# One-expert feed-forward: rows gathered slot by slot through an inverted token list, where they were scattered

## Chip, cores and metric

The kernel runs on one core of a Trainium2 chip. The metric is the device time of one execution in microseconds (us). Engines are named as in the profile: PE (matrix products; PEld is its weight load), DVE (vector), ACT (scalar), POOL (GpSimd), and SP, which only issues DMAs.

## What is computed

The reference is a stack of blocks on a tensor of 8 x 512 rows of 128 numbers. The change concerns its one-expert feed-forward, which runs twice, before and after a six-layer windowed attention. Every row is normalised, a product with `gate_w` scores it against 8 experts, and the best expert alone counts:

```
def _L0_ffn_ref(x, gate_w, w1, b1, w2, b2):
    x_flat = x.reshape(-1, D)
    router_probs = jax.nn.softmax(x_flat @ gate_w, axis=-1)
    expert_idx = jnp.argmax(router_probs, axis=-1)
    expert_w = jnp.take_along_axis(router_probs, expert_idx[:, None], axis=1)[:, 0]
    for e in range(NUM_EXPERTS):
        h = jax.nn.gelu(x_flat @ w1[e] + b1[e], approximate=False)
        y = h @ w2[e] + b2[e]
        out = out + jnp.where(expert_idx == e, expert_w, 0.0)[:, None] * y
...
x = x + 0.5 * _L0_ffn_ref(_layernorm(x, axis=-1), ...)
x = x + _L0_attn_ref(_layernorm(x, axis=-1), ...)
x = x + 0.5 * _L0_ffn_ref(_layernorm(x, axis=-1), ...)
```

After it come causal attention with a two-expert feed-forward, a recurrence, and the causal block again. The change touches none of these.

## The kernel before

The 4096 rows (tokens) lie in SBUF as 32 tiles of 128. The kernel sorts them by expert into 40 slots of 128 rows (`SLOTS = TILES + EXPERTS`), each slot owned by one expert and padded with empty places, so that a slot needs the weights of one expert only.

One use of the stage goes so. DVE normalises rows into `H` and marks each batch of four tiles in `h_ready`; PE turns them and multiplies by the gate (`expert_pre`, L1574); DVE marks the chosen expert (`one_hot`); PE counts the marks with two products (L1593, L1594). DVE's `route` (L2456 on) then works out for each token its place in the 40 slots: `where`, and as an integer `slot_of` (L2483). It goes on, in the same chain of waits, to the expert of each slot (`expert_of`, L2490), and to the bias column of each slot (`b1s`, L2491 to L2497), and only then raises `routed`. All five engines meet at a barrier (`PH_MOE1`, `PH_MOE2`).

After the barrier POOL issues 32 indirect DMAs (L1040), one for each tile, that write the rows of `H` to their places in the DRAM tensor `xs`, which SP had cleared with zeros once (L738). Meanwhile SP reads `expert_of` and loads the weights of the first 8 slots into a ring of eight (`weights`, L753 and L755, 2 x 256 KB a slot). SP then waits for all 32 scatters and brings `xs` back in five DMAs of eight slots each (L769) into `XS`. PE turns a group of four slots (`turn`, L1146), ACT copies it out, and the slots run: up projection (L1613, 16 column blocks a pair of slots), GELU with the slot's bias on ACT (L2039), down projection (L1625) and the second bias (L1627). PE turns groups 0 and 1 before slot 0, and group g + 2 after the last slot of group g. DVE copies each finished group into `XS` (L2505), SP writes it to `ys`, and POOL gathers the rows back in token order (L1054). Weights of slot j are loaded once slot j - 8 is done. While DVE adds the gathered rows to `X` (L2514), the next attention starts.

The order of each engine's work is written by hand; waits are on named semaphores. `chain.link` issues an instruction and waits for its end, `chain.add` issues without the wait. The big scratch `arena` is shared by many tiles: the routing scratch (`before`, `along`, `hits`, `biased` and so on) lies at the same addresses as `XS`.

Of the kernel before, what the change touches and what calls it, by code (L numbers as in the profile page):

```python
# [16 lines left out]
F32 = mybir.dt.float32  # L17
# [7 lines left out]
P = 128  # L25
# [285 lines left out]
class RoutedPhase:  # L311
# [3 lines left out]

    RING = 8
    GROUPS = SLOTS // TPB
    MOVES = GROUPS // 2
    CONSTANTS = 7

    def __init__(self, sem):
        self.cleared = sem("s_cleared")
# [4 lines left out]
        self.scattered = sem("s_scattered")  # L327
        self.x_in = [sem(f"s_x_in{k}") for k in range(self.MOVES)]
# [111 lines left out]
def build(nc, d, out):  # L440
    ctx = ExitStack()
    with ctx:
# [78 lines left out]
        Vx = [take(TPB, HEADS * 32) for _ in range(2)]  # L521
        PT = [take(4 * 512) for _ in range(2)]
# [41 lines left out]
        at[0] = 2 * TILES * P  # L564
# [3 lines left out]
        slots = take(SLOTS)  # L568
# [5 lines left out]
        where = take(TILES)  # L574

# [43 lines left out]
        xs = nc.dram_tensor("xs", [SLOTS * P, P], F32, kind="Internal").ap()  # L619
# [73 lines left out]
        def _(sp):  # L693
# [30 lines left out]
            def load_experts(a):  # L724
# [66 lines left out]
            barrier(sp, PH_LAYERS)  # L791
            barrier(sp, PH_MOE2)
# [60 lines left out]
        def _(pool):  # L853
# [166 lines left out]
            def routing_constants(use):  # L1020

                n = S1.CONSTANTS * use
                pool.memset(before, 1.0).then_inc(S1.consts, 1)
                pool.memset(along, 1.0).then_inc(S1.consts, 1)
                pool.iota(full, pattern=[[P, TILES]], base=0, channel_multiplier=0,
                          allow_small_or_imprecise_dtypes=True).then_inc(S1.consts, 1)
                pool.iota(slots, pattern=[[1, SLOTS]], base=0, channel_multiplier=0,
                          allow_small_or_imprecise_dtypes=True).then_inc(S1.consts, 1)
                pool.iota(lane, pattern=[[0, 8]], base=0, channel_multiplier=1,
                          allow_small_or_imprecise_dtypes=True).then_inc(S1.consts, 1)  # L1030
                pool.wait_ge(S1.consts, n + 5)
# [111 lines left out]
        def _(pe):  # L1143
# [420 lines left out]
            def expert_pre(v0):  # L1564
# [23 lines left out]
                if use < 2:  # L1588
# [6 lines left out]
                        .then_inc(S1.counted, 1)  # L1595

            def routed_experts(use):

                def turn(g):
                    n = S1.group(use, g)  # L1600
                    pe.wait_ge(S1.x_in[g // 2], 16 * (use + 1))
                    if n >= 2:
                        pe.wait_ge(S1.T_ev, n - 1)
                    turn_rows(5 + g % 2, XS[:, TPB * g:TPB * (g + 1), :], S1.T_done)
# [27 lines left out]
                up(0)  # L1632
                for j in range(SLOTS):
# [172 lines left out]
        def _(act):  # L1806
# [216 lines left out]
            def routed_experts(use):  # L2023
# [19 lines left out]
                turned(1)  # L2043
                for j in range(SLOTS):
# [8 lines left out]
            act.wait_ge(S1.routed, 1)  # L2053
# [5 lines left out]
            act.wait_ge(S1.routed, 2)  # L2059
# [111 lines left out]
        def _(dve):  # L2171
# [284 lines left out]
            def route(use):  # L2456
# [26 lines left out]
                chain.link(dve.tensor_copy(slot_of[:], where))  # L2483
# [6 lines left out]
                chain.link(dve.tensor_copy(expert_of[:], owned))  # L2490
# [139 lines left out]

            chain.link(dve.tensor_tensor(pos[:], pos[:], row(arow[:, 1, :]), ALU.add))
            chain.link(dve.tensor_tensor(pos[:], pos[:], row(crow[:, 1, :]), ALU.add))
            routed_experts(0)
# [238 lines left out]
```

## Time and profile before

| | |
|---|---|
| three runs | 5322.42, 5329.07, 5330.49 us; median 5329.07 |
| the profiled execution | 5318.18 us, span 5316.4 us |
| first use, first scatter issued to first turning product | 73.5 to 120.1 us |
| first use, slots in work | 120 to 232 us |
| second use, first scatter to first turning product | 2492.1 to 2538.1 us |
| busy over the span | PE 82%, DVE 62%, ACT 49%, POOL 34% |

In the rows a start time in us comes first, then a duration, then engine, line and operation; `xN` is a count of instructions merged into one row; `[t <-who]` is idle time before it and what ended it. A DMA's row on an engine is the issue alone; its landing comes later. Times below a microsecond given as "ns" are of one instruction.

### The profile page before, as it was taken

What the parts mean: (1) busy time and instruction counts of PE and PEld (TensorE: products, weight loads), DVE (VectorE), ACT (ScalarE), POOL (GpSimd) and SP (SyncE); (2) the same over time, 40 slices, a digit from 0 to 9 for tenths busy, and PEclk for the clock granted to TensorE, in tenths of its full rate; (3) what the DMA queues carried; (4) which work ended last, traced back from release to release, by engine and by line L of the source; (5) the groups of instructions that cost most, each with busy time, mean ns of one, the idle gap of its engine ahead of it and who ended that gap; (6) DMA issues with size and microseconds to landing.
All of it is one profiled execution on the core that took longest, in us unless ns stands there. A gap on an engine that the chain in (4) does not pass through costs nothing.

```text
span 5316.4 us, 114879 instructions
## 1 busy us (share of the span) xinstructions
PE 4368.5 (82%) x42998; PEld 2570.7 (48%) x42998; DVE 3312.7 (62%) x15380; ACT 2603.0 (49%) x5100; POOL 1806.4 (34%) x3712
## 2 busy tenths in 40 slices
PE   2789999999999999982779999777860079999999
PEld 2645555555555555542633446545530034446777
DVE  2187777777777777743057662499999957772111
ACT  1346777777777777751324553444430024553333
POOL 3155666666666666653033220000000022220000
PEclk9879999999999999985978998888875567998999
DMA  4500000000000000001601000010000000000000
GB/s 124 156 11 2 2 12 2 6 8 2 7 7 2 12 2 6 2 2 44 171 12 39 1 1 3 23 26 16 16 17 17 0 12 1 1 1 3 5 5 7
DMA packets 131691, 104.42 MB, mean 20 GB/s; under 512 B 22048, under 2 KB 110400, under 8 KB 131136
## 3 DMA queue, kind: packets, MB, share of 16 engines
q1 hardware_dynamic: 127040, 88.67, 6.1%
q0 software_dynamic: 4096, 8.40, 0.5%
q8 instruction: 342, 5.60, 0.4%
q14 instruction: 213, 1.74, 0.1%
HBM read 74.56 MB, written 22.48 MB: 18 GB/s over the span
## 4 chain that ended last, share of the span: by engine, by line
PE 58%; DVE 21%; POOL 8%; ACT 7%; issue 5%; DMA 1%; SPq 0%; POOLq 0%; DVEq 0%; ACTq 0%; PEldq 0%
PE ps L1698 6%; PE ps L1690 6%; PE ps L1276 5%; PE ps L1316 5%; PE ps L1261 4%; PE ps L1461 4%; PE ps L1473 4%; PE ps L1237 3%; PE ps L1247 3%; DVE arena L2767 3%; DVE arena L2747 2%; PE ps L1502 2%; PE ps L1146 2%; ACT arena L1880 2%; ACT arena L1862 2%
## 5 line engine op out<-in xcount | busy, mean ns | idle before, releaser
L2247 DVE CUSTOM_DVE_ANT_0 arena<-ps,mask_win 128x256 f32<-128x256 f32 (+1 forms) x3072 | 1008.9, 386 | 258.1 <-PE ps L1261 256.6
L1862 ACT ACTIVATE arena<-ps 128x512 f32<-128x512 f32 (+1 forms) x1536 | 752.0, 543 | 564.5 <-PE ps L1276 561.9
L1276 PE MATMUL ps<-arena 32*64 32x384 f32 (+2 forms) x6144 | 744.9, 479 | 74.2 <-ACT arena L1862 73.6
L1261 PE MATMUL ps<-arena 32*64 32x192 f32 (+2 forms) x12288 | 696.7, 324 | 12.7 <-DVE arena L2247 12.3
L1698 PEld LDWEIGHTS ps<-w,arena 128*128 128x128 f32 x4096 | 546.2, 195 | 268.2 <-issue 223.6
L2127 ACT ACTIVATE arena<-ps,eb 128x512 f32<-128x512 f32 x512 | 351.9, 688 | 562.0 <-PE ps L1690 561.9
L2420 DVE CUSTOM_DVE_ANT_0 arena<-ps,mask_cau 128x512 f32<-128x512 f32 (+3 forms) x1024 | 446.5, 487 | 264.1 <-PE ps L1461 261.7
L1979 ACT ACTIVATE arena<-ps 128x512 f32<-128x512 f32 (+2 forms) x768 | 363.3, 526 | 468.7 <-PE ps L1473 468.5
L1698 PE MATMUL ps<-w,arena 128*128 128x128 f32 x4096 | 553.0, 279 | 28.5 <-ACT arena L2127 28.5
L955 POOL TENSOR_SCALAR_AFFINE_SELECT arena<-arena 128x1024 f32<-128x1024 f32 x384 | 420.8, 1096 | 394.7 <-ACT arena L1862 393.0
L1690 PE MATMUL ps<-arena,w 128*128 128x512 f32 x1024 | 534.6, 605 | 0.4
L1473 PE MATMUL ps<-arena 32*128 32x512 f32 (+2 forms) x1536 | 493.7, 630 | 24.6 <-ACT arena L1979 24.6
L1261 PEld LDWEIGHTS ps<-arena 32*64 32x64 f32 x12288 | 380.8, 134 | 269.6 <-DVE arena L2247 94.2
L1461 PE MATMUL ps<-arena 32*128 32x512 f32 (+3 forms) x2048 | 432.4, 522 | 23.1 <-DVE arena L2420 18.8
L1316 PE MATMUL ps<-arena 128*32 128x256 f32 (+1 forms) x6144 | 389.0, 372 | 14.4 <-POOL arena L960 14.4
L1007 POOL TENSOR_SCALAR_AFFINE_SELECT arena<-arena 128x512 f32<-128x512 f32 (+1 forms) x192 | 154.1, 804 | 714.1 <-ACT arena L1979 714.1
L1146 PE MATMUL ps<-ident,arena 128*128 128x128 f32 x912 | 170.2, 318 | 272.9 <-DMA arena<-xs 120.8
L2648 DVE SCALAR_TENSOR_TENSOR X<-ps,C,X 128x128 f32<-128x128 f32 x320 | 90.2, 344 | 470.4 <-PE ps L1698 470.4
L960 POOL TENSOR_SCALAR_AFFINE_SELECT arena<-arena 128x1040 f32<-128x1040 f32 (+1 forms) x384 | 342.9, 893 | 26.3
L920 POOL TENSOR_SCALAR nv<-mv 128x4 f32<-128x4 f32 (+3 forms) x136 | 32.4, 238 | 823.9 <-DVE mv L2184 819.3
L1276 PEld LDWEIGHTS ps<-arena 32*64 32x64 f32 x6144 | 217.9, 133 | 151.0 <-ACT arena L1862 147.1
L1461 PEld LDWEIGHTS ps<-arena 32*128 32x128 f32 x2048 | 195.5, 210 | 188.8 <-issue 85.2
(318 smaller groups left out, 7829.3 us busy)
## 6 DMA issues: line engine op xcount, KB each, us to landing
w<-in_L_w_dram SPq DMA_DIRECT2D x160, 256.0 KB, 3.1
arena<-xs SPq DMA_DIRECT2D x10, 512.0 KB, 6.9
ys<-arena SPq DMA_DIRECT2D x10, 512.0 KB, 4.5
xs<-zero SPq DMA_DIRECT2D x1, 2560.0 KB, 11.2
w<-in_L_w_dram SPq DMA_DIRECT2D x1, 2048.0 KB
scr_k<-arena SPq DMA_DIRECT2D x8, 256.0 KB, 2.3
scr_v<-arena SPq DMA_DIRECT2D x8, 256.0 KB, 2.8
scr_f<-arena SPq DMA_DIRECT2D x8, 256.0 KB, 3.2
```

What stands on the lines that cost most here:

```text
L955: pool.affine_select(out=a, in_=a, compare_op=ALU.is_ge, fill=0.0, base=0, pattern=[[0, 8], [1, P]], channel_multiplier=-1).then_inc(L.mas ...
L1261: m = pe.matmul(ps[64 * h:64 * h + 64, bank, s.at(v) + lo:s.at(v) + hi], Q[p][r][rows, v, q0:q0 + 64], K[p][r][rows, s.k0 + lo:s.k0 + hi], ...
L1276: m = pe.matmul(out[64 * h:64 * h + 64, :, lo:hi], K[p][r][rows, t.k0 + lo:t.k0 + lo + 64], Q[p][r][rows, 0:2, t.q0 + lo:t.q0 + hi], start ...
L1316: x = pe.matmul(ps[32 * g:32 * g + 32, L.SUMS, t.q0:t.q0 + t.w], Vx[p][:, t.block, at:at + 32], PTs[m % L.SLOTS][:, (2 * k + v) * t.w:(2 * ...
L1461: m = pe.matmul(ps[:, g, s.at(v):s.at(v) + s.kw], Q[p][r][rows, v, s.tile * P:(s.tile + 1) * P], K[p][r][rows, s.k0:s.k0 + s.kw], start=Tr ...
L1473: pe.matmul(ps[:, 4 + k % 2, 0:w].rearrange("p (v q) -> p v q", q=t.w), K[p][r][rows, t.k0:t.k0 + P], Q[p][r][rows, t.vs[0]:t.vs[-1] + 1, ...
L1690: pe.matmul(out if use else out.rearrange("p (i t) -> p i t", t=P), E1(e)[:, c * P:(c + 1) * P], rows(g), start=True, stop=True).then_inc( ...
L1698: m = pe.matmul(ps[:, 2 + e % 2, i * P:(i + 1) * P], hid[c % 2][:, i * P:(i + 1) * P], E2(e)[:, c, :], start=(c == 0 and i == 0), stop=(c ...
L1862: act.activation(PTs[m % L.SLOTS][:, k * w:(k + 1) * w], bank[:, 0:w], exp, scale=-1.0)\
L1979: act.activation(PT[i % 2][:, k * w:(k + 1) * w], ps[:, 4 + k % 2, 0:w], exp, scale=-1.0)\
L2247: x = dve.tensor_tensor_reduce(out=seen, in0=bank[:, s.at(v):s.at(v) + s.kw], in1=mask, scale=1.0, scalar=NO_SCORE, op0=ALU.add, op1=ALU.m ...
L2420: m = dve.tensor_tensor_reduce(out=junk[:, g, s.at(v):s.at(v) + s.kw], in0=ps[:, g, s.at(v):s.at(v) + s.kw], in1=mask, scale=1.0, scalar=N ...
```

## The change

`xs` goes. Instead SP writes `H` in plain token order to a DRAM tensor `hs`, one DMA for each batch as soon as `h_ready` says so, ahead of the barrier. POOL then gathers for each of the 40 slots the 128 rows that it holds, straight into `XS`, four gathers to a semaphore, so that PE can turn group g when its own four have landed. For that the kernel needs the inverse of `slot_of`, the token of each place (`token_of`). It is found so: `up_to[p, t, j]` is the number of token (p, t) where its slot is j or later, else 0; `in_tile[p, t, q]` is 1 where the token's place within its slot is q; the sum over tiles of the products `in_tile` transposed by `up_to` (32 products of 128 x 128 by 128 x 40) gives sums over the tokens at place q in slot j or later, and the difference of neighbouring columns is the token itself. `in_tile` is made in four parts (`MARKS`), each marked for PE. The bias columns move behind the barrier, into `tile_biases`, with a semaphore of their own (`biased`) for which PE waits before the first down product and ACT before the first GELU. The routing scratch moves away from `XS`, and two additions on `pos` move from ahead of the slots to behind them.

```
@@ block.sync
-            sp.dma_start(xs.rearrange("(j p) f -> p j f", p=P), zero[:].unsqueeze(1).broadcast_to([P, SLOTS, P]))\
-                .then_inc(S1.cleared, 16)
+            def rows_out(use):
+                for b in range(BATCHES):
+                    sp.wait_ge(h_ready, BATCHES * use + b + 1)
+                    sp.dma_start(hs.rearrange("(t p) f -> p t f", p=P)[:, TPB * b:TPB * (b + 1)], tiles(H, b))\
+                        .then_inc(S1.rows_out, 16)
+            rows_out(0)
             sp.wait_ge(loaded, n[0])
             barrier(sp, PH_MOE1)
...
                 for j in range(S1.RING):
                     weights(j)
-                sp.wait_ge(S1.scattered, 16 * TILES * (use + 1))
-                for k in range(S1.MOVES):
-                    sp.dma_start(XS[:, 8 * k:8 * k + 8], xs.rearrange("(j p) f -> p j f", p=P)[:, 8 * k:8 * k + 8])\
-                        .then_inc(S1.x_in[k], 16)
...
@@ block.gpsimd
+                pool.iota(edges, ...)   pool.iota(place, ...)   pool.iota(number, ...)
             def routed_experts(use):
-                pool.wait_ge(S1.routed, use + 1)
-                pool.wait_ge(S1.cleared, 16)
-                for t in range(TILES):
-                    pool.indirect_dma_start(xs, bass.IndirectOffsetOnAxis(ap=slot_of[:, t:t + 1], axis=0),
-                                            H[:, t, :], None).then_inc(S1.scattered, 16)
-                pool.wait_ge(S1.scattered, 16 * TILES * (use + 1))
+                pool.wait_ge(S1.inverted, use + 1)
+                pool.wait_ge(S1.rows_out, 16 * BATCHES * (use + 1))
+                for j in range(SLOTS):
+                    pool.indirect_dma_start(XS[:, j, :], None, hs,
+                                            bass.IndirectOffsetOnAxis(ap=token_of[:, j:j + 1], axis=0))\
+                        .then_inc(S1.x_in[j // TPB], 16)
@@ block.tensor
+                    for t in range(TILES):
+                        if t % (TILES // S1.MARKS) == 0:
+                            pe.wait_ge(S1.marked, S1.MARKS * use + t // (TILES // S1.MARKS) + 1)
+                        m = pe.matmul(ps[:, 3, 0:SLOTS], in_tile[:, t, :], up_to[:, t, :], start=(t == 0),
+                                      stop=(t == TILES - 1), skip_group_check=True)
+                    m.then_inc(S1.summed, 1)
...
-                    pe.wait_ge(S1.x_in[g // 2], 16 * (use + 1))
+                    pe.wait_ge(S1.x_in[g], 16 * TPB * (use + 1))
...
                 up(0)
+                pe.wait_ge(S1.biased, use + 1)
@@ block.vector, route
-                chain.link(dve.tensor_copy(slot_of[:], where))
+                chain.add(dve.tensor_copy(slot_of[:], where))
+                by_tile = [P, TILES, SLOTS]
+                chain.link(dve.tensor_tensor(up_to, where.unsqueeze(2).broadcast_to(by_tile),
+                                             edges.unsqueeze(1).broadcast_to(by_tile), ALU.is_ge))
+                chain.link(dve.tensor_reduce(above, up_to, AX_X, ALU.add))
+                chain.add(dve.tensor_tensor(up_to, up_to, number.unsqueeze(2).broadcast_to(by_tile), ALU.mult))
+                chain.link(dve.scalar_tensor_tensor(out=low, in0=above, scalar=-float(P), in1=where, op0=ALU.mult,
+                                                    op1=ALU.add))
+                n = TILES // S1.MARKS
+                for k in range(S1.MARKS):
+                    of = slice(n * k, n * (k + 1))
+                    dve.tensor_tensor(in_tile[:, of], place.unsqueeze(1).broadcast_to([P, n, P]),
+                                      low[:, of].unsqueeze(2).broadcast_to([P, n, P]), ALU.is_equal)\
+                        .then_inc(S1.marked, 1)
                 (hits, owned as before)
-                chain.link(dve.tensor_copy(expert_of[:], owned))
+                dve.tensor_copy(expert_of[:], owned).then_inc(S1.routed, 1)
+                dve.wait_ge(S1.summed, use + 1)
+                chain.link(dve.tensor_copy(total, ps[:, 3, 0:SLOTS]))
+                chain.link(dve.tensor_tensor(total[:, 0:SLOTS - 1], total[:, 0:SLOTS - 1], total[:, 1:], ALU.subtract))
+                dve.tensor_copy(token_of[:], total).then_inc(S1.inverted, 1)
+            def tile_biases(use):
                 (owner, hits, four products and four sums as before)
-                m.then_inc(S1.routed, 1)
+                m.then_inc(S1.biased, 1)
             def routed_experts(use):
+                tile_biases(use)
```

## Rows read from the trace of the kernel before

**Rows 1.** The page: the span, and busy time by engine.

```profile
span 5316.4 us, 114879 instructions
PE 4368.5 (82%) x42998; PEld 2570.7 (48%) x42998; DVE 3312.7 (62%) x15380; ACT 2603.0 (49%) x5100; POOL 1806.4 (34%) x3712
```

**Rows 2.** The chain that ended last, first use: start, duration, what.

```profile
73.54 1.73 POOL xs L1040
...
83.16 0.96 POOL xs L1040
...
113.50 2.22 DMA xs<-arena,C
115.73 4.29 DMA arena<-xs
120.07 1.97 PE ps L1146 x8
122.04 3.26 PE ps L1613 x16
```

**Rows 3.** The same chain, second use.

```profile
2492.10 1.10 POOL xs L1040
...
2501.10 0.96 POOL xs L1040
...
2533.70 4.38 DMA arena<-xs
2538.13 1.98 PE ps L1146 x8
```

**Rows 4.** Timeline of the first routing, DVE's instructions.

```profile
64.97 0.18 DVE L2483 CAST C<-arena 128x32 uint32<-128x32 f32 x1
65.19 0.49 DVE L2486 TENSOR_TENSOR arena<-arena 128x320 f32<-128x320 f32 x1
...
71.28 0.71 DVE L2496 TENSOR_TENSOR arena<-arena,eb 128x320 f32<-128x320 f32 x1
72.03 0.49 DVE L2497 TENSOR_REDUCE arena<-arena 128x40 f32<-128x320 f32 x1
72.76 0.69 DVE L2631 TENSOR_TENSOR pos<-pos,arow 128x512 f32<-128x512 f32 x1 [0.25 <-DVEq L660]
```

**Rows 5.** Timeline: PE's weight loads, before the routing and among the slots.

```profile
50.56 3.54 PEld L1574 LDWEIGHTS ps<-gate_w,arena 128*128 128x128 f32 x16
...
2544.80 0.97 PEld L1613 LDWEIGHTS ps<-arena,w 128*128 128x128 f32 x8
```

**Rows 6.** Stretches: busy by engine, PEclk granted, DMA share, GB/s.

```profile
150.00:175.00 25.00, 23.16 (x175) 20.66 (x175) 1.38 (x2) 11.27 (x39) 0.00 (x0) 1.00 0.74 213
...
2492.00:2534.00 42.00, 0.00 (x0) 0.00 (x0) 0.00 (x0) 0.00 (x0) 30.87 (x32) 0.50 0.46 150
```

**Rows 7.** Landing times: scatters of 82 to 85 us; all gathers from `ys`.

```profile
DMA to landing us min/median/max: 4.2/4.4/4.7
...
DMA to landing us min/median/max: 2.4/2.6/6.0
```

**Rows 8.** Timeline after the first use: gathers beside DVE's work.

```profile
262.47 0.69 DVE L2546 TENSOR_TENSOR arena<-arena,crow 128x512 f32<-128x512 f32 x1
...
262.72 1.27 POOL L1054 DMA_INDIRECT w<-ys,C  x1 [0.31 <-issue]
264.30 0.94 POOL L1054 DMA_INDIRECT w<-ys,C  x1 [0.30 <-issue]
```

**Rows 9.** The chain among the slots: the same step one group apart.

```profile
146.18 1.15 ACT arena L2039 x4
...
157.31 1.15 ACT arena L2039 x4
```

**Rows 10.** Landing of the first ring's weight loads, 73 to 100 us.

```profile
DMA to landing us min/median/max: 2.7/4.1/5.0
```

**Rows 11.** Timeline behind the first use's slots.

```profile
243.61 1.16 DVE L2514 SCALAR_TENSOR_TENSOR X<-w,r,X 128x128 f32<-128x128 f32 x4 [10.59 <-DMA w<-ys,C]
```

More of the change, by code:

```diff
@@ L318 @@
     MOVES = GROUPS // 2
-    CONSTANTS = 7
+    CONSTANTS = 10
+    MARKS = 4
     def __init__(self, sem):
-        self.cleared = sem("s_cleared")
         self.consts = sem("s_consts")
@@ L326, in __init__ @@
         self.routed = sem("s_routed")
-        self.scattered = sem("s_scattered")
-        self.x_in = [sem(f"s_x_in{k}") for k in range(self.MOVES)]
+        self.rows_out = sem("s_rows_out")
+        self.marked = sem("s_marked")
+        self.summed = sem("s_summed")
+        self.inverted = sem("s_inverted")
+        self.biased = sem("s_biased")
+        self.x_in = [sem(f"s_x_in{g}") for g in range(self.GROUPS)]
         self.w_in = [sem(f"s_w_in{k}") for k in range(self.RING)]
@@ L521, in build @@
         Vx = [take(TPB, HEADS * 32) for _ in range(2)]
+        at_PT = at[0]
         PT = [take(4 * 512) for _ in range(2)]
@@ L563, in build @@
         slot_of = C[:, 0:TPB, :].rearrange("p a b -> p (a b)").bitcast(U32)
-        at[0] = 2 * TILES * P
+        in_tile = A
+        part = [at_PT + 4 * 512 * q for q in range(3)]
+        at[0] = part[0]
+        up_to = take(TILES, SLOTS)
         before = take(P)
@@ L567, in build @@
         full = take(TILES)
-        slots = take(SLOTS)
+        place = take(P)
+        above, low = take(TILES), take(TILES)
+        token_of = take(SLOTS).bitcast(U32)
+        assert at[0] <= part[1]
+        at[0] = part[1]
+        slots, edges, number = take(SLOTS), take(SLOTS), take(TILES)
         lane = take(8)
@@ L574, in build @@
         where = take(TILES)
+        total = take(SLOTS)
+        assert at[0] <= part[2]
         CH = RecurrencePhase.CHUNK
@@ L618, in build @@
         scr_g = nc.dram_tensor("scr_g", [chunks, BATCHES, HEADS, CH], F32, kind="Internal").ap()
-        xs = nc.dram_tensor("xs", [SLOTS * P, P], F32, kind="Internal").ap()
+        hs = nc.dram_tensor("hs", [TILES * P, P], F32, kind="Internal").ap()
         ys = nc.dram_tensor("ys", [SLOTS * P, P], F32, kind="Internal").ap()
@@ L791, in _ @@
             barrier(sp, PH_LAYERS)
+            rows_out(1)
             barrier(sp, PH_MOE2)
@@ L1030, in routing_constants @@
                           allow_small_or_imprecise_dtypes=True).then_inc(S1.consts, 1)
-                pool.wait_ge(S1.consts, n + 5)
+                pool.iota(edges, pattern=[[P, SLOTS]], base=0, channel_multiplier=0,
+                          allow_small_or_imprecise_dtypes=True).then_inc(S1.consts, 1)
+                pool.iota(place, pattern=[[1, P]], base=-P, channel_multiplier=0,
+                          allow_small_or_imprecise_dtypes=True).then_inc(S1.consts, 1)
+                pool.iota(number, pattern=[[P, TILES]], base=0, channel_multiplier=1,
+                          allow_small_or_imprecise_dtypes=True).then_inc(S1.consts, 1)
+                pool.wait_ge(S1.consts, n + 8)
                 pool.affine_select(out=before, in_=before, compare_op=ALU.is_ge, fill=0.0, base=-1,
@@ L2043, in routed_experts @@
                 turned(1)
+                act.wait_ge(S1.biased, use + 1)
                 for j in range(SLOTS):
@@ L2052, in _ @@
             barrier(act, PH_MOE1)
-            act.wait_ge(S1.routed, 1)
             routed_experts(0)
@@ L2058, in _ @@
             barrier(act, PH_MOE2)
-            act.wait_ge(S1.routed, 2)
             routed_experts(1)
@@ L2489, in route @@
                 chain.link(dve.tensor_scalar(owned, owned, float(EXPERTS - 1), None, ALU.min))
-                chain.link(dve.tensor_copy(expert_of[:], owned))
+                dve.tensor_copy(expert_of[:], owned).then_inc(S1.routed, 1)
[4 more added lines that the diff above has]
+            def tile_biases(use):
+                over = [P, SLOTS, EXPERTS]
                 chain.link(dve.tensor_scalar(owner, owned, lane[:, 0:1], None, ALU.is_equal))
@@ L2629, in _ @@
             barrier(dve, PH_MOE1)
+            routed_experts(0)
             chain.link(dve.tensor_tensor(pos[:], pos[:], row(arow[:, 1, :]), ALU.add))
             chain.link(dve.tensor_tensor(pos[:], pos[:], row(crow[:, 1, :]), ALU.add))
-            routed_experts(0)
             layers()
```

## The prediction

> **What bounds the kernel now.** I read the page first: PE is busy for 82% of a span of 5316.4 us [rows 1], so at large this is a PE kernel, and a change in one stage is worth only what PE's gaps there are worth. Then the chain that ended last, at the first use of the one-expert stage: from 73.54 us it is nothing but POOL issuing 32 scatters, about 1.264 us apart, until the last, issued at 113.50, lands at 115.73; then the move from `xs` into `XS`, 4.29 us; then PE turns eight tiles (1.97 us) and starts the first up projection at 122.04 [rows 2]. The second use repeats it: 2492.10 to 2538.13, first up projection at 2538.13 + 1.98 = 2540.1 [rows 3]. So twice some 46 us pass in which PE does nothing. The view by stretches bears it out: PE has no instruction in 2492 to 2534, and is busy 23.16 us of 25 once the slots run [rows 6]. In that steady part four slots take 157.31 - 146.18 = 11.13 us, 2.78 us a slot [rows 9]. This sets what a later supply of rows would have to beat.
>
> **Part one: the routing gets longer.** All of it lies on the path, since POOL cannot gather before `token_of` is there. DVE's elementwise price comes from two rows: 320 elements take 0.49 us and 512 take 0.69 us [rows 4], which is 1.04 ns an element; 1280 elements are then 0.69 + 768 x 1.04 ns = 1.49 us, and 1024 are 1.22 us. The cast to `slot_of` ends at 65.15 [rows 4]. Behind it:
> - mark, reduce and multiply, 1280 elements each: 3 x 1.49 = 4.5 us; `low`, 32 elements, 0.2 (the price of the cast, 0.18); four short waits, 0.15. End: 70.0.
> - the first quarter of `in_tile`, 1024 elements: 1.22. End: 71.2. The three others follow 1.2 us apart, then `hits` to `expert_of`, some 1.5 us as now, all in DVE until about 76.4, beside PE.
> - 32 products on PE. The nearest row is the gate's: 16 pairs of load and product of 8 columns in 3.54 us, 0.221 us each [rows 5]. The turning of 128 columns beside them goes at the same pace in the timeline, so 40 columns should too. 32 x 0.221 = 7.1 us. A quarter of them (1.8) takes longer than a quarter of marks (1.2), so after the first wait PE is the slower: end 78.3. The other bound is the pace among the slots, 0.97/8 = 0.121 us [rows 5]: then DVE's last mark at 74.9 plus 1 us decides, 75.9, but DVE is itself busy until 76.4, so the gain is some 2 us a use. PE has done nothing for over 10 us by then, as it had before the gate's products, so I take the slow price. Of its two levels, 1.2 and 2.4 GHz, the second use has the granted clock 0.50 (the lower) while PE waits, and the first use's slots have 1.00 [rows 6].
> - DVE sees the end some 0.2 later and makes three passes over 40 numbers, 0.22 each with its wait. End: 79.1.
>
> Against that, the bias columns leave this chain: it ended at 72.03 + 0.49 = 72.52 [rows 4]. Net: +6.6 us a use. The step from there over the barrier to POOL's first issue stays 73.54 - 72.52 = 1.0 us. Bounds of the net: +4.5 (fast products) to +9: the product of 320 elements with a strided operand takes 0.71 for 0.49 [rows 4], and 5.7 us of wide passes at that ratio are 2.5 dearer.
>
> **Part two: 8 gathers for 32 scatters and a move.** PE turns groups 0 and 1 before the first up projection, so the eighth gather (index 7) counts, not the fourth. Its issue lies as far behind the first as the eighth scatter now: 83.16 - 73.54 = 9.6 us, and 2501.10 - 2492.10 = 9.0 us [rows 2, 3]; the first use's first scatter is the slower one (1.73 against 1.10). Landing: the scatters issued at that point, beside the burst of weight loads, took 4.2 to 4.7 us, median 4.4 [rows 7]. A gather reads DRAM where these write it; where the last scatter landed in 2.22 [rows 2], the median gather from `ys` took 2.6 [rows 7], so I add 0.4: 4.8 us. The worst gather, 6.0, is the upper bound.
>
> What is new is DVE's bias work, now running beside these gathers for about 6 us. A gather that ran beside a DVE operation on two SBUF tensors took 1.27 us against 0.94 for its neighbour [rows 8], +0.33. For the five gathers that fall in that time I take +0.7 in the first use, where the slow first issue is in the 9.6 already and two additions on `pos` ran beside it, and +1.4 in the second. Bounds: 0, and five times the 0.63 by which the first issues differ, 3.2.
>
> The Trainium skill has a rule that speaks against this placing: "SBUF — State Buffer", section "Who interferes with whom", says that DVE and GpSimd share one port pair, that whoever comes first holds it for its whole instruction and the other is fully blocked. By this rule each of the five could wait out a whole DVE operation. The rows on gathers beside DVE agree in direction, and show a third of a microsecond and no more.
>
> PE then turns only the second group after the last landing: 1.0 us, half of 1.97.
>
> First use: 73.5 + 6.6 + 9.6 + 0.7 + 4.8 + 1.0 = 96.3, where it was 122.0: 25.7 us earlier. Second use: 2492.1 + 6.6 + 9.0 + 1.4 + 4.9 + 1.0 = 2515.0, where it was 2540.1: 25.1 us earlier. Sum 50.8 us.
>
> **What I cost at nothing, and what covers it.** The 32 further gathers: 1.264 us a slot against PE's 2.78 [rows 2, 9]; group 2 (index 11) is issued at about 96, landed at 100, and wanted at 107. The weights of the first ring: issued from 80 on in steps of 1.6 us, landing in 4.1 (at most 5.0) [rows 10], so slot 0 has its own at 85, slot 7 by 97 and needs it at 116. They were hidden under the scatters and still have 10 us of cover at slot 0; without it they would cost 5 us. The later weights lead by 8 slots, 22 us; DMA is at 213 GB/s in the slots [rows 6], and the gathers add 64 KB each 1.264 us, 50 GB/s, to some of it. The bias columns end near 86, ahead of the first GELU near 98. SP's eight writes of `H` are queued behind the loads of the first layer and before the barrier; SP has nothing behind them but the barrier, and the last batch is there at 50 us, 25 us before the barrier. The clearing of `xs` was off the path, so its going gains nothing. Three more iotas on POOL stand before a wait of over 8 us for DVE's statistics. The additions on `pos`, 2 x 0.7, now stand behind the last copy of a group at 232 and ahead of DVE's 10.59 us of idle time [rows 11].
>
> **The rivals.**
> - *The small version.* The landings beside the burst of weights and DVE's hold on POOL both come at their dear end: landing 6.0 for 4.8, DVE's hold 3.2 for 0.7 and 1.4, routing +9 for +6.6: 6.1 and 5.3 us dearer, 11.4 in all, gain 39 us: 5290. For it: eight gathers fall wholly into the burst. Against: the scatters in the same burst spread only from 4.2 to 4.7.
> - *The large version.* PE's products at 0.121 us, no hold: 2 + 0.7 and 2 + 1.4, 6.1 more, gain 57: 5272. For: the first use's granted clock was never seen low. Against: the gate's products in that stretch took 0.221 all the same.
> - *It does not do what it says.* The gathers give the rows late to the slots themselves: POOL becomes the bound of the stage instead of PE. This starts when a gather takes more than PE's 2.78 us a slot, over twice the 1.264 seen, for instance because each waits for DVE or for weights. PE turns the last group ahead of the last 8 slots (22 us), and at r us a gather that group is there at 80 + 40 r + 3; the stage ends where it does now, at 232, when r is 3.2. Beyond that the change is slower: at r = 4 by 33 us a use, 66 in all, 5395. For it: only the rule on the port. Against: 64 gathers and 64 scatters in this trace, all issued in 1.0 to 2.0 us, many beside a busy DVE.
>
> **How the numbers follow.** Profiled execution 5318.2 - 50.8 = 5267.4 us; the median of the runs lies 10.9 above it, and against this median, which I forecast, 5329.1 - 50.8 = 5278. Chances: this sum 0.70, small version 0.17, large 0.09, POOL as bound and slower 0.02, something between (faster, but by under 35 us) 0.02. Range: runs of one kernel spread from 5318 to 5330, so 5 us at each end join the two versions' 5272 and 5290: 5265 to 5295. About 0.2% (10.7 us) is what a measurement of this kernel can tell from no change. All but the third rival and a part of "between" are faster by more: 0.96; within, 0.02; slower, 0.02.
>
> **What would show it.** In the profile after: PE's 32 products of about 0.22 us, ending 13 us after the cast to `slot_of`; POOL's first gather 6.6 us later than the first scatter was; the eighth landed 15 us after that; no row of the chain on POOL once the slots run, and still 11.1 us for four of them; PE's first up projection some 25 us earlier in each use, and everything behind shifted by the same. Wrong would be: gathers further apart than 2 us, a PE that waits for `XS` or `w` between slots, or a stage behind the slots that takes back part of the gain.

## The result

The changed kernel is faster, by about half of what was forecast. Twelve runs of each kernel: median 5298.53 us (5281.31 to 5317.22) against 5322.55 (5304.04 to 5330.49), ratio 0.9955 with a 95% interval of 0.9943 to 0.9967, so 24 us gained (18 to 30), where 50.8 were forecast. The median lies 3.5 us above the upper end of the range, 5295. Two repeats gave 0.9942 (0.9929 to 0.9956) and 0.9934 (0.9915 to 0.9953), 31 and 35 us.

The chain that ended last (the pieces of work each of which released the next), in the profile of the changed kernel, first use (start, duration, what):

```profile
17.87 6.29 DVE stats L2212 x32
...
68.79 1.24 DVE arena L2527
70.07 13.89 PE ps L1625 x64
85.67 1.17 POOL arena L1066
87.14 1.37 POOL arena L1066
95.10 5.81 DMA arena<-hs,arena
100.96 1.11 PE ps L1172 x4
102.07 1.72 PE ps L1645 x8
```

And the kernel before at the point from which both can be measured, DVE's statistics of the second use (those of the first use start at 18.82 there):

```profile
2437.45 6.29 DVE stats L2180 x32
```

The second use after:

```profile
2430.91 6.30 DVE stats L2212 x32
...
2483.11 13.89 PE ps L1625 x64
2507.46 6.08 DMA arena<-hs,arena
2513.59 1.12 PE ps L1172 x4
2514.71 1.72 PE ps L1645 x8
```

What the reader is to see against [rows 2, 3]: the long row of POOL's scatters has gone, and PE's first up projection comes 102.07 - 17.87 = 84.2 us behind the statistics, where it was 122.04 - 18.82 = 103.2; in the second use 83.8 where it was 102.7. That is 19 us a use, not 25. And there is a row that my sum did not have in this size: 13.89 us of PE for the products of the inversion, twice. They are 64 instructions, not 32.

To tell the stages from the rest I cut every profile at the same five points of the timeline: the start of DVE's first statistics, of the first up projection, of DVE's last copy into `XS`, of the addition of `A` to `X` ahead of the second use, and the same again. (The timeline has the first up projection 0.2 us earlier than the chain above.) "Lead" is statistics (second use: that addition) to first up projection, "slots" from there to the last copy, "outside" the layers between the uses and all that follows the second. "Stages gain" is by how much leads and slots together are shorter than in the first row. The work outside is the same in all kernels, but for two additions on `pos`, 0.7 us each, that the change moves there. All in us:

| profile | lead 1 | slots 1 | lead 2 | slots 2 | stages gain | outside |
|---|---|---|---|---|---|---|
| before | 103.1 | 109.7 | 107.1 | 109.8 | | 4867.8 |
| before_again | 103.2 | 109.7 | 107.1 | 109.9 | -0.2 | 4864.4 |
| after | 84.0 | 110.9 | 88.2 | 114.2 | 32.4 | 4900.0 |
| after_again | 84.0 | 110.9 | 89.4 | 111.0 | 34.4 | 4862.4 |
| after_third | 83.7 | 114.0 | 88.2 | 116.0 | 27.8 | 4868.2 |
| e_noinv | 64.8 | 110.9 | 68.6 | 111.0 | 74.4 | 4877.4 |
| e_early | 79.0 | 112.6 | 82.9 | 112.7 | 42.5 | 4890.6 |
| e_half | 80.1 | 111.6 | 83.4 | 114.0 | 40.6 | 4872.9 |
| e_bf16 | 75.2 | 110.9 | 79.4 | 111.0 | 53.2 | 4870.7 |
| e_latew | 80.6 | 112.7 | 84.6 | 114.2 | 37.6 | 4863.0 |
| e_bf16_early | 70.6 | 115.7 | 74.5 | 116.7 | 52.2 | 4883.2 |
| e_bf16_warm | 74.9 | 111.6 | 80.0 | 111.0 | 52.2 | 4887.6 |
| e_bf16_early_warm | 70.2 | 111.6 | 74.3 | 115.6 | 58.0 | 4873.5 |
| e_bias_first | 83.5 | 110.9 | 88.7 | 111.0 | 35.6 | 4860.4 |

Three things stand in it. For one kernel the leads are steady to 0.3 us in the first use and to 1.2 us in the second. The slots are longer in every kernel that gathers, by 1.2 us at the least and by up to 7. And "outside" moves between 4860 and 4900 us, whatever the kernel, with PE's granted clock averaged over the execution: the four profiles with a mean of 0.883 or less have 4883 to 4900 us (after, e_early, e_bf16_early, e_bf16_warm), the ten with 0.884 or more 4860 to 4877. The first profile of the changed kernel has the lowest clock, 0.878, and 4900.0 us; its third has 0.884 and 4868.2. The whole runs show the same: of the changed kernel's twelve the one at 0.878 took 5317.22 us, the one at 0.888 5281.31. That profiled execution took 5317.22 us, 1 us less than the profiled one before; whoever compared just these two would have seen no gain at all.

### The profile page after: what moved, and what is told of

Read it like the earlier page. It is cut to its first block, busy times and chain, and to the rows that moved or that the text cites. A ratio compares the mean times of both kernels' runs of the same rounds, so it can differ in the third digit from the quotient of the medians.

```text
span 5315.1 us, 115184 instructions
## 1 busy us (share of the span) xinstructions
PE 4435.4 (83%) x43126; PEld 2611.7 (49%) x43126; DVE 3333.7 (63%) x15402; ACT 2603.2 (49%) x5100; POOL 1819.5 (34%) x3734
## 4 chain that ended last, share of the span: by engine, by line
PE 60%; DVE 20%; ACT 7%; POOL 7%; issue 5%; DMA 1%; SPq 0%; POOLq 0%; DVEq 0%; ACTq 0%; PEldq 0%
PE ps L1731 6%; PE ps L1723 6%; PE ps L1302 5%; PE ps L1342 5%; PE ps L1287 4%; PE ps L1487 4%; PE ps L1499 4%; PE ps L1263 3%; PE ps L1273 3%; PE ps L1528 3%; DVE arena L2822 3%; DVE arena L2802 2%; PE ps L1172 2%; ACT arena L1913 2%; ACT arena L1895 2%
## 5 line engine op out<-in xcount | busy, mean ns | idle before, releaser
L1499 PE MATMUL ps<-arena 32*128 32x512 f32 (+2 forms) x1536 | 505.7, 646 | 24.1 <-ACT arena L2012 24.0
```

The source lines that it names most:

```text
L1499: pe.matmul(ps[:, 4 + k % 2, 0:w].rearrange("p (v q) -> p v q", q=t.w), K[p][r][rows, t.k0:t.k0 + P], Q[p][r][rows, t.vs[0]:t.vs[-1] + 1, ...
```

## The experiments

### Both kernels again

The kernel before, unchanged.

> The kernel before, unchanged, timed against itself: a measure of the spread. Both theories expect a ratio of 1.000 within its interval. Theory A (the two stages gain some 38 us together, and what the whole run shows less than that is the spread of TensorE's granted clock from execution to execution): the part of the run outside the two stages lasts as long as in the kernel before, whose first profile has 2171.6 us from the first normed row of the layers to their end and 2776 us behind the second start, but each of these moves by 10 us or more between executions of one kernel. Theory B (an idle PE ahead of a busy stretch is paid back, so a shorter wait makes what follows slower): the parts stay within 5 us of the first profile.

Measured: ratio 1.0001 (0.9992 to 1.001); layers 2185.1 us where the first profile has 2201.2 from the last copy on, and the rest 2679.3 for 2666.6. Parts with the same instructions move by 13 to 16 us between executions of one kernel, and theory B's 5 us do not hold. (The lengths that the expectation gives begin a little elsewhere; the table has all from the same points.)

> The changed kernel, unchanged: a second profile and a second ratio. Both theories expect the wait ahead of the slots 19 us shorter in each use than before. Theory A: layers and rest near the kernel before's 2171.6 and 2776 us on the mean of several profiles, ratio about 0.993 to 0.996 and not always the same. Theory B: layers and rest longer than these again, by some 12 and 24 us as in the first profile, ratio 0.9955.

Measured: 0.9942 (0.9929 to 0.9956); stages 34.4 us shorter, outside 4862.4 us, below the kernel before. Theory B's 12 and 24 us outside did not come again.

> The changed kernel once more. Its stages gained 32.4 and 34.4 us in the two profiles so far, its runs 24 and 31 us. If the difference is only the spread of what lies outside the stages (4863 to 4900 us in eleven profiles of ten kernels with the same instructions there), this ratio lies about 0.9937 (33 us) within its interval, and the stages again gain 32 to 35 us in the profile. If the changed kernel is slower outside the stages by 5 to 10 us of its own, the ratio lies at 0.9950 again and layers and rest are near 4880 or above.

Measured: 0.9934 (0.9915 to 0.9953). Outside 4868.2, so no cost of its own there; the stages gained less than expected, 27.8, since both runs of the slots were long, 114.0 and 116.0.

### Does a gain in the stages reach the end? The inversion left out

```
-                    for t in range(TILES):
-                        ...
-                        m = pe.matmul(ps[:, 3, 0:SLOTS], in_tile[:, t, :], up_to[:, t, :], ...)
...
-                (up_to, above, low, in_tile)
...
-                dve.wait_ge(S1.summed, use + 1)
-                (total, its difference, the cast)
+                chain.link(dve.tensor_copy(token_of[:, TILES:SLOTS], number[:, 0:SLOTS - TILES]))
+                dve.tensor_copy(token_of[:, 0:TILES], number).then_inc(S1.inverted, 1)
```

> Leaves out the inversion: no up_to, no in_tile, no 32 products; POOL gathers the tokens in plain order, so the rows of each slot are not those of its expert. Stage: the first gather comes 19 us earlier than in the changed kernel, as the cast to slot_of and the first gather lie 21.6 us apart there and about 2.5 us without. Theory A: both stages together gain 38 us over the changed kernel, total 5222 to 5235 where the kernel before has 5322, ratio 0.983 to 0.986 near the full 76 us. Theory B: only about 60% of a stage's gain reaches the total (24 of 38 us), so 76 us of gain in the stages give 46 in the total, ratio 0.991.

Measured: ratio 0.9856 (0.9838 to 0.9875) on a kernel before of 5326.86, so 77 us (67 to 86); the stages gained 74.4. Within that interval all of it reaches the end, and theory B, with 46 us, falls. The lead is 19.2 us shorter than in the changed kernel; 18.8 of these pass before the first gather and are the price of the inversion on the path, some 40% of the 46 us that the scatters and the move had cost.

### The price of a product

Half of the 32 products:

```
+                        if t % 2:
+                            continue
```

> Leaves out every second of the 32 products of the inversion (the tokens found are then not the right ones; they are kept within 0 to 4095). Theory of two instructions (each product of 32-bit numbers is two instructions on PE, 64 in all at 0.217 us each, and PE's 13.9 us set the end of the routing): first gather some 7 us earlier than in the changed kernel in each use, less the 0.2 us of a clamp. My forecast's price (0.22 us a product): 3.5 us earlier. In the total 14 against 7 us below the changed kernel, within the spread of executions.

PE's timeline in e_half, first use:

```profile
70.73 7.05 PE L1627 MATMUL ps<-arena 128*128 128x40 f32 x32 [11.61 <-DVE arena L2529]
```

16 products, 32 instructions, 7.05 us: 0.44 us a product and 0.22 an instruction. Two instructions as cause is borne out. (The turnings of a tile by `pe.transpose`, also of 32-bit numbers, have one instruction each: x4 for a group of four.) The lead fell by only 3.9 us of the 6.8 in the first use, because the eighth gather, issued at 89.1 us, landed 8.5 us later, where it took 5.8 in the changed kernel. The weight loads in the same burst were slower there too (median 5.9 us to landing for 4.3); why is open. The total, 0.9943 (0.992 to 0.9966), can't tell 7 from 14 us.

The same inversion in 16-bit operands. The number of a token is split into its partition and its tile:

```
+                mark, high = up_to[:, :, 0, :], up_to[:, :, 1, :]
...
+                chain.link(dve.tensor_tensor(high, mark, number.unsqueeze(2).broadcast_to(by_tile), ALU.mult))
+                chain.add(dve.tensor_scalar(mark, mark, lane[:, 0:1], None, ALU.mult))
...
-                        m = pe.matmul(ps[:, 3, 0:SLOTS], in_tile[:, t, :], up_to[:, t, :], start=(t == 0),
+                        m = pe.matmul(ps[:, 3, 0:2 * SLOTS], in_tile[:, t, :],
+                                      up_to[:, t].rearrange("p h j -> p (h j)"), start=(t == 0),
...
+                chain.link(dve.scalar_tensor_tensor(out=total, in0=ps[:, 3, SLOTS:2 * SLOTS], scalar=float(P),
+                                                    in1=total, op0=ALU.mult, op1=ALU.add))
```

> The inversion in 16-bit operands: the marks times the token's partition (0 to 127) and the marks times its tile (0 to 31), 80 columns, both exact in bf16, so each product is one instruction. Two instructions as cause: 32 instructions at 0.22 us or less end some 7 us after the first quarter of marks in place of 13.9, and DVE has one or two wide passes more (1.5 us each at most): first gather 4 to 7 us earlier a use, total 8 to 14 us below the changed kernel, ratio about 0.9925. Rival, that the 32 waits and loads of 128 columns set the pace whatever the type: no gain, ratio as the changed kernel's 0.995 or a little above.

PE and DVE in the timeline of e_bf16:

```profile
69.11 0.55 DVE L2525 TENSOR_SCALAR arena<-arena 128x1280 bf16<-128x1280 bf16 x1
...
74.48 0.53 PEld L1626 LDWEIGHTS ps<-arena 128*128 128x128 bf16 x8 [0.61 <-DVE arena L2531]
74.49 0.72 PE L1626 MATMUL ps<-arena 128*128 128x80 bf16 x8 [0.42 <-DVE arena L2531]
...
75.61 0.18 DVE L2540 CAST arena<-arena 128x40 int32<-128x40 f32 x1
75.70 0.19 DVE L2542 COPY arena<-ps 128x40 f32<-128x40 f32 x1
```

Eight products now take 0.72 us, with 80 columns for 40, where eight took 3.47 (13.89 / 4). Half as many instructions explains a factor of two of this; the rest is the pace of one, 0.09 us for 0.217, with the granted clock at 0.50 in both in the second use. The expectation did not have this second part, and no run takes it apart. PE waits for DVE's marks and ends with them, and DVE goes from `expert_of` to the sums without a pause. The lead is 8.8 us shorter in the first use, more than the 4 to 7 expected, and the ratio 0.9895 (0.9873 to 0.9918): 56 us on 5319, 53.2 in the stages. This version is faster than the kernel before and than the changed one. The rival, a pace set by loads whatever the type, is refuted.

### The landing beside the burst of weights

```
                for j in range(S1.RING):
+                    if j == 2:
+                        sp.wait_ge(S1.x_in[1], 16 * TPB * (use + 1))
                    weights(j)
```

> The changed kernel, but SP issues the weights of slots 2 to 7 only when the second group of rows has landed. If the landing of 5.8 us of the eighth gather is its share in the burst of weight loads, it falls to the 2.6 us of gathers on their own, and the slots start 3 us earlier in each use. If it is the random reading of DRAM rows, it stays at 5 to 6 us. The weights of slot 2 are then issued as PE starts and are needed 5 us later, landing in 3 to 4: if that cover is too thin, PE waits at slots 2 to 7 and the gain is lost again.

Landing of the gathers of 94 to 97 us, among them the eighth; the second fence is the changed kernel's, 94 to 96 us:

```profile
DMA to landing us min/median/max: 2.4/2.4/2.5
```

```profile
DMA to landing us min/median/max: 5.1/5.4/5.8
```

The burst is the cause of the landing of 5.8 us: without it a gather lands in 2.4 us. The lead fell by 3.4 and 3.6 to 4.8 us. The slots took back 1.8 us of it in the first use. PE waited for weights once, 0.2 us, so it was not the thin cover. One up and one down projection right behind that wait took 2.03 and 1.83 us, where they took 1.16 and 1.06 in the changed kernel; on such slow products see "Why the slots got longer". The total is 0.9933 (0.9913 to 0.9954).

The trace shows a way that no run tested. `expert_of`, all that the weight loads need, is there at 74.8 us in the changed kernel, but SP issues the first load at 85.8, behind the barrier, and so together with the first gather (85.7). Loads ahead of the barrier would land before the gathers, if nothing else that the barrier guards stands against it.

### DVE's hold on the gathers

```
+                tile_biases(use)
                dve.wait_ge(S1.summed, use + 1)
```

(and no longer behind the barrier)

> The changed kernel with the bias columns worked out while DVE waits for the 32 products (9 us idle there), and no longer beside the gathers. If DVE's work holds POOL up, the first two gathers, 1.17 and 1.37 us in the changed kernel, take 1.05 and 0.95 as where DVE rests, and the first up projection comes 0.5 to 0.6 us earlier in each use; else nothing moves.

POOL in e_bias_first, one execution:

```profile
86.27 1.17 POOL L1066 DMA_INDIRECT arena<-hs,arena  x1 [54.01 <-DVEq L677]
87.74 0.95 POOL L1066 DMA_INDIRECT arena<-hs,arena  x1 [0.30 <-issue]
```

The second gather goes from 1.37 to 0.95 us, the first stays at 1.17: one gather held up, by 0.42 us, and the first use's lead 0.5 us shorter. In the second use none was held up. Which one is held shows in the changed kernel's timeline, where the first two rows are of the first use and the others of the second:

```profile
86.96 0.71 DVE L2550 TENSOR_TENSOR arena<-arena,eb 128x320 f32<-128x320 f32 x1
87.14 1.37 POOL L1066 DMA_INDIRECT arena<-hs,arena  x1 [0.30 <-issue]
...
2499.96 0.94 POOL L1066 DMA_INDIRECT arena<-hs,arena  x1 [0.30 <-issue]
2500.00 0.71 DVE L2550 TENSOR_TENSOR arena<-arena,eb 128x320 f32<-128x320 f32 x1
```

The gather that began inside a DVE product of two SBUF tensors, with 0.53 us of it left, took 0.42 longer; the one that began 0.04 us before such a product took its usual time. The gather of [rows 8] fits too: it began with 0.44 us left and took 0.33 longer. The Trainium skill ("SBUF — State Buffer", "Who interferes with whom") says that a DVE instruction with two SBUF inputs contends with a GpSimd instruction that reads SBUF, over shared ports that are an exclusive lock, not a shared bandwidth. These rows agree with it: the gather pays for the rest of DVE's operation, and only where DVE began first.

### Why the slots got longer

A part of it is the same in every kernel with gathers. ACT must load another function table before the first GELU. First use, ACT and PE, before and then after:

```profile
122.69 1.28 ACT L2039 ACT_TABLE_LOAD   x1
125.25 1.16 PE L1625 MATMUL ps<-w,arena 128*128 128x128 f32 x8
```

```profile
103.86 1.28 ACT L2072 ACT_TABLE_LOAD   x1 [1.16 <-PE ps L1645]
106.36 1.16 PE L1657 MATMUL ps<-w,arena 128*128 128x128 f32 x8 [0.87 <-ACT arena L2072]
```

In both profiles of the kernel before, the load starts straight behind ACT's second copy and runs beside the first up projection. In all twelve profiles with gathers it starts only when that projection is done. From the first up projection to the first down projection it is 125.25 - 121.94 = 3.3 us before and 106.36 - 101.86 = 4.5 after: these are the 1.2 us of the best runs of the slots. The changed kernel's ACT has one wait more in front of that GELU, for `biased`; whether this wait holds the load back was not tested.

For the rest, group 1 was turned after slot 1, on PE and ACT, so that the first up projection waits for four gathers:

```
                 turn(0)
-                turn(1)
                 up(0)
...
                     down(j)
+                    if j == 1:
+                        turn(1)
```

> The changed kernel with group 1 turned after slot 1 and not ahead of slot 0, on PE and ACT. The first up projection then waits for the fourth gather and not the eighth, issued 5.0 us earlier: 5 us a use, 10 in all over the changed kernel. Theory A: ratio 0.9935 or so. Theory B: 6 of the 10 us arrive, 0.9943. A third view, that gathers of the eighth to the eleventh place are late and PE waits at the turning of group 1 instead: no gain; it would show as idle time of PE ahead of the turning of group 1.

Measured: lead 5.0 and 5.3 us shorter, slots 1.7 longer than the changed kernel's shortest in each use, ratio 0.9923 (0.9907 to 0.9939). PE did not wait for the rows of group 1, so the third view falls, but a third of the gain went in the slots. Most of that is no loss of pace: the turning of group 1 (0.5 us) and the wait for ACT behind it (0.83) now lie in the slots, where they lay in the lead.

> The 16-bit inversion together with group 1 turned after slot 1. If the two gains are independent: the sum of the two, 4 to 7 and 4 us a use over the changed kernel, total 16 to 22 us below it, ratio about 0.991.

Measured: 0.9906 (0.9886 to 0.9926), the ratio that was expected, but no better than e_bf16's alone. The lead fell by another 4.6 and 4.9 us, the slots took 4.8 and 5.7 more, of which the moved turning is some 1.4. PE in the second use of e_bf16_early, and the stretches of the same time (busy by engine, granted clock, DMA share, GB/s):

```profile
2481.92 2.08 PE L1647 MATMUL ps<-arena,w 128*128 128x128 f32 x8
...
2491.01 1.16 PE L1647 MATMUL ps<-arena,w 128*128 128x128 f32 x8
```

```profile
2478.00:2490.00 12.00, 11.04 (x46) 9.60 (x45) 0.00 (x0) 4.52 (x17) 8.94 (x11) 0.50 0.67 201
2490.00:2500.00 10.00, 9.08 (x68) 7.96 (x68) 0.69 (x1) 4.16 (x15) 7.56 (x9) 1.00 0.63 178
```

An up projection's eight instructions take 2.08 us at the granted clock 0.50 (1.2 GHz) and 1.16 at 1.00 (2.4 GHz). PE started the slots at 2475 after a long idle time and had the low level for some 15 us, to 2490. In the kernel before the second use has a mean of 0.72 over the first 6 us, so by this estimate the upper level came after some 3.4:

```profile
2538.00:2544.00 6.00, 5.21 (x30) 4.77 (x31) 0.00 (x0) 4.44 (x11) 0.00 (x0) 0.72 1.21 290
```

There PE turned eight tiles in one go and went straight on to 16 instructions of up projection. In the changed kernel it has four tiles, a pause of 4 to 6 us, then four more; in e_bf16_early four tiles, a pause of 0.7, the up projections, a pause of 0.9. But the order of work alone does not decide it: in the changed kernel's six uses PE had the upper level within 4 us of the first up projection in three (110.9 to 111.0 us of slots) and after 11 to 15 us in the other three (114.0 to 116.0), with the same instructions. What decides between them no run shows. If the slow start is what lengthens the slots, work for PE ahead of the turning must help:

```
+                for k in range(32):
+                    pe.matmul(ps[:, 7, 0:P], ident[:], ones[:], start=True, stop=True, skip_group_check=True)
                 turn(0)
```

> The 16-bit inversion, group 1 turned after slot 1, and 32 unread products on PE ahead of the turning of group 0. In e_bf16_early the slots took 115.7 and 116.7 us in place of 110.9 and so took back nearly all of the 4.7 us by which they began earlier. If that is PE at its lower level for 11 to 13 us (products of 128 columns at 0.24 us an instruction, granted clock 0.51 in the second use), the filler brings them to 109 to 111 us and the total 10 us below e_bf16_early, ratio about 0.988. If it is late rows or weights, the slots stay at 115 to 117 us and PE's rows show it waiting for XS or w.

PE in the first use, then the stretches of the second:

```profile
76.74 9.67 PE L1665 MATMUL ps<-ones,ident 128*128 128x128 f32 x64 [1.57 <-DVEq L678]
...
88.61 2.05 PE L1647 MATMUL ps<-arena,w 128*128 128x128 f32 x16 [0.69 <-ACT arena L2068]
92.34 1.16 PE L1659 MATMUL ps<-w,arena 128*128 128x128 f32 x8 [1.68 <-ACT arena L2077]
```

```profile
2466.00:2478.00 12.00, 9.55 (x65) 8.81 (x64) 0.00 (x0) 4.05 (x10) 8.97 (x10) 0.85 1.00 288
2478.00:2490.00 12.00, 11.07 (x61) 9.58 (x61) 0.69 (x1) 4.91 (x17) 8.95 (x11) 0.73 0.70 206
```

First use: 111.6 us of slots for 115.7, 16 instructions of the first up projections in 2.05 us for 3.78, so the slow start is shown as the cause of these 4 us. In the second use the clock was up, but at 2474, behind a pause of 1.76 us, PE's instructions went back to 0.26 us each and stayed there until 2484, and the slots took 115.6. The pause by itself does not explain this fall, since the first use has one of 1.68 us at the same place and none follows. The filler speeds up the start and does not keep PE from falling back. Ratio 0.9901 (0.9882 to 0.9919), stages 58.0 shorter, the most of all.

> The 16-bit inversion with products that nobody reads, on PE, where it waits for the first rows (32 ahead of the turning of group 0, 14 between groups 0 and 1, each two instructions). Theory: the slots last 1.2 us longer in the changed kernel than before (up to 4.4) because PE starts them at its lower level; with PE kept busy it starts at the higher: the slots fall from 111 to 108 to 109 us, the turnings from 1.1 to 0.7, total some 4 us below e_bf16 if the filler ends before the rows land. Rival, that the slots are longer because gathers and weights meet in the DMA engines: no change of the slots.

Measured: 111.6 and 111.0 us of slots, as without the filler (110.9 and 111.0), ratio 0.9918 (0.9903 to 0.9934). In the first use the first up projections were fast here too (1.95 us for 16 instructions, 3.41 in the second use), but then came the wait for ACT and its table load, longer by what PE was faster (1.68 us of idle PE for 0.87), and then the slow level, from 98.6 to about 102. PE, then the stretch:

```profile
98.59 2.08 PE L1647 MATMUL ps<-arena,w 128*128 128x128 f32 x8
100.46 1.69 PE L1659 MATMUL ps<-w,arena 128*128 128x128 f32 x8
102.49 1.16 PE L1647 MATMUL ps<-arena,w 128*128 128x128 f32 x8
```

```profile
98.60:102.00 3.40, 3.40 (x17) 3.35 (x16) 0.00 (x0) 1.14 (x4) 2.68 (x3) 0.53 0.54 172
```

So where group 0 and 1 are turned ahead of slot 0, the filler gained nothing in this profile: a miss of the expectation. From the first up to the first down projection it took 3.6 us and not 4.5, 0.9 gained, and the slow products behind it took some 1.6.

## Why the prediction was wrong

Step by step, first use (second in brackets), counted from the statistics to the first up projection:

- *What bounds the kernel, and that PE's gap is worth its full length.* Right. Over the eleven profiles with gathers that have a ratio of their own, the stages gained 45.9 us on the mean and the runs beside them 43. One by one: 27.8 to 34.4 in the stages and 24 to 35 in the runs for the changed kernel, 74.4 and 77 for e_noinv, 42.5 and 41 for e_early, 53.2 and 56 for e_bf16. The widest gaps are 40.6 and 30 (e_half) and 52.2 and 44 (e_bf16_warm).
- *DVE's part of the routing.* Right to 0.1 us: 1.49 forecast for each wide pass and 1.41 to 1.50 seen in the chain, 1.22 and 1.24 for a quarter of the marks.
- *"32 products ... 32 x 0.221 = 7.1 us".* This is the step that failed, with 13.89 us. I read [rows 5] as 16 products, but the last two batches are eight tiles and eight products: the row's x16 counted two instructions to each product of 32-bit numbers. The code and the count side by side would have told: 4 tiles a batch, x8 in a batch. The pace per instruction, 0.221, was right (0.217). With it the routing grew by 13.1 (13.0) us and not 6.6. Two uses: 12.9 us of the 50.8. Even my range for the net, 4.5 to 9, did not hold it.
- *The eighth gather's issue.* 9.4 (8.9) us behind the first, where 10.3 (10.4) were forecast with DVE's hold. The hold was over-priced: one gather by 0.42 us in the first use and nothing to be seen in the second, where I had 0.7 and 1.4. I counted five gathers that fall in DVE's bias work; only one began inside a DVE product with more than 0.15 us of it left.
- *The landing.* 5.81 (6.08) for 4.8 (4.9; my working gives 4.8 for both and no reason for the 4.9, and the terms of the first use add up to 96.2, not 96.3). The dear end, 6.0, was nearly right, and e_latew names the cause. I had added 0.4 for reading against writing to the burst's 4.4, but the burst costs a gather more than it costs a scatter. That this miss and that of the hold, 2.2 and 2.4 us, cancel is luck.
- *Behind the first up projection: "still 11.1 us for four of them".* Right in the steady part, wrong at the start. The slots took 1.2 to 6.2 us longer in each use: 1.2 since ACT's table load no longer lies beside the first up projection, the rest where PE kept its lower level for longer. Neither is in my sum, which put the start of the slots at nothing. In the three profiles it took 5.6, 2.4 and 10.5 us of both uses together.

Sum for the profile on record: 50.8 - 12.9 (products) + 2.4 (hold and issue) - 2.2 (landing) leaves 38.1, and 38.0 were seen in the leads; the slots took 5.6: 32.4. With the products priced right, the same sum would have forecast 38 us, near 5291. Of the rivals the small version was nearest in size, but for other reasons: not the hold, not strided passes. POOL never became the bound of the stage: behind the first three, the gathers of the first use came 1.25 us apart to the last.

What is left, 32.4 us in the stages of that profile against a gain of 24 in the first set of runs, is within the spread: the two repeats gave 31 and 35. A cost of the changed kernel outside the stages can't be excluded below some 10 us. Three profiles of it average 4876.9 and two of the kernel before 4866.1, but the one with 4900.0 had the low clock; at 0.884 and 0.885 it is 4868.2 for 4867.8 and 4864.4. What makes the mean clock differ from one execution to the next no run shows.

## What to carry to other kernels

Before pricing an operation by a row, divide the row's count by what the code does in that stretch: here one product of 32-bit numbers was two instructions, and the same work in 16-bit operands, exact for numbers that are split small enough, took a fifth of the time per product in this kernel. An indirect gather in the order of use, started as soon as its own indices are there, beats a scatter with a round trip through DRAM, but then the search for the indices is on the path and must be as short as anything else on it. And where the wait ahead of PE's work changes, look at how PE's first fifteen microseconds run and what the other engines do in them, not only at when they begin.

## What the runs showed of the hardware

- After a long idle time PE reached its upper level within 4 us of its first work in the kernel before. In the changed kernel the same instructions had it within 4 us of the first up projection in some uses and after 11 to 15 in others; in e_bf16_early it came after 15 (granted clock 0.50 from 2478 to 2490, 1.00 after). A pause of 1.8 us behind some 15 us of work, 10 of it filler, was followed by the lower level for 10 us in one use, and one of 1.7 us by none in the other.
- The granted clock can miss a low level: in the first use of e_bf16_early it reads 1.00 from 87 to 100 us, where an up projection's eight instructions take 2.08 us for 1.16. It is not blind there, though: in the first use of e_bf16_warm it reads 0.53 from 98.6 to 102. The duration of a known group tells the level in both.
- ACT's load of a function table took 1.28 us. The first down projection came 3.3 us behind the first up projection where the load began beside that, and 4.5 where it began behind it.
- A gather that began inside a DVE product of two SBUF tensors, with 0.44 or 0.53 us of it left, took 0.33 or 0.42 us longer; one that began just before such a product took no longer.
- A gather of 128 rows of 512 bytes lands in 2.4 us with no weight loads beside it and in 5.1 to 5.8 beside weight loads, at 310 to 334 GB/s for the core (8.5 once, in e_half); the scatters in the same burst took 4.2 to 4.7.
- DVE worked a 16-bit pass by a per-partition factor over 1280 numbers in 0.55 us, where the products of two tensors and the sums of that length take 1.48 to 1.49, in 16 bits too.
- Executions of one kernel have parts of the same instructions that differ by up to 40 us in 4870, the longer ones at the lower mean granted clock (0.878 against 0.884 to 0.887 in the three profiles of the changed kernel), so a change of 30 us can be read from the stage that it touches long before the total shows it.
